# Inverting sums of exponentials between two block transposes in a two-layer cross-attention and feed-forward kernel

### What does this kernel compute?

```python
# layer 0: cross attention, experts; layer 1: cross attention, a magnitude of two products
x = x + L0_xattn(layernorm(x), ctx, ...)       # x 2048x256, ctx 1601x256, 16 heads of 16
x = x + L0_ffn(layernorm(x), ...)              # 2 shared and 8 routed experts, top 2
x = x + L1_xattn(layernorm(x), ctx, ...)
x = x + L1_ffn(layernorm(x), ...)              # sqrt(real^2 + imag^2)

# both attentions
score = einsum('bhqd,bhkd->bhqk', q, k) / sqrt(16)
alpha = softmax(score, axis=-1)                # exp(score) / sum of exp(score)
context = einsum('bhqk,bhkd->bhqd', alpha, v)
return context @ wo + bo
```

### What does the change do?

The inversion becomes a helper. A 32x32 block transpose brings the 32 partitions of a block into the free dimension, so that partition r of block n holds query 32n + r and one column in 32 holds its sum. These 16 columns (8 in a half of 256 queries) are inverted into a small tile, and a second block transpose, which reads each inverse 32 times, spreads them back over the 32 partitions. The memset, the shuffle and the wide reciprocal go. Two semaphore counts grow by one a unit or half.

```diff
+        inverse = sb("inverse", [P, CH // GROUP], F32)
...
+            def invert_sums(sums, into, b, signal, n):
+
+                blocks = sums.shape[1] // GROUP
+                by_query = into.rearrange("p (n r) -> p n r", r=GROUP)
+                nc.vector.transpose(into, sums).then_inc(signal, 1)
+                dve.wait_ge(signal, n + 1)
+                nc.vector.reciprocal(inverse[:, 0:blocks], by_query[:, :, HD * (1 - b)]).then_inc(signal, 1)
+                dve.wait_ge(signal, n + 2)
+                nc.vector.transpose(into, inverse[:, 0:blocks].unsqueeze(2).broadcast_to([P, blocks, GROUP])).then_inc(signal, 1)
+                dve.wait_ge(signal, n + 3)
...
             def finish(u):
...
-                nc.vector.memset(g.marker[:], 0.0)
-                nc.vector.stream_shuffle(spread, osum, [HD * (1 - b)] * GROUP).then_inc(chain_step, 1)
-                dve.wait_ge(chain_step, 3 * u + 1)
-                nc.vector.reciprocal(spread, spread).then_inc(chain_step, 1)
-                dve.wait_ge(chain_step, 3 * u + 2)
+                invert_sums(osum, spread, b, chain_step, 4 * u)
...
             def finish_halves():
...
-                    nc.vector.memset(g.marker[:], 0.0)
-                    nc.vector.stream_shuffle(spread[:, cols], osum[:, cols], [0] * GROUP).then_inc(tail_step, 1)
-                    dve.wait_ge(tail_step, done + 2)
-                    nc.vector.reciprocal(spread[:, cols], spread[:, cols]).then_inc(tail_step, 1)
-                    dve.wait_ge(tail_step, done + 3)
+                    invert_sums(osum[:, cols], spread[:, cols], 1, tail_step, done + 1)
```

More of the change, by code:

```diff
@@ L1106, in finish @@
                 dve.wait_ge(out_read, u + 1)
-                nc.vector.memset(g.marker[:], 0.0)
-                nc.vector.stream_shuffle(spread, osum, [HD * (1 - b)] * GROUP).then_inc(chain_step, 1)
-                dve.wait_ge(chain_step, 3 * u + 1)
-                nc.vector.reciprocal(spread, spread).then_inc(chain_step, 1)
-                dve.wait_ge(chain_step, 3 * u + 2)
+                invert_sums(osum, spread, b, chain_step, 4 * u)
                 nc.vector.scalar_tensor_tensor(osum if b else packed(c, i), osum, g.lanes[:, b:b + 1], spread,
                                                ALU.mult, ALU.mult).then_inc(chain_step, 1)
-                dve.wait_ge(chain_step, 3 * u + 3)
+                dve.wait_ge(chain_step, 4 * u + 4)
                 if b:
@@ L1358, in finish_halves @@
                     done += 1
-                    nc.vector.memset(g.marker[:], 0.0)
-                    nc.vector.stream_shuffle(spread[:, cols], osum[:, cols], [0] * GROUP).then_inc(tail_step, 1)
-                    dve.wait_ge(tail_step, done + 2)
-                    nc.vector.reciprocal(spread[:, cols], spread[:, cols]).then_inc(tail_step, 1)
-                    dve.wait_ge(tail_step, done + 3)
+                    invert_sums(osum[:, cols], spread[:, cols], 1, tail_step, done + 1)
                     nc.vector.scalar_tensor_tensor(osum[:, cols], osum[:, cols], g.lanes[:, 1:2], spread[:, cols],
                                                    ALU.mult, ALU.mult).then_inc(tail_step, 1)
-                    dve.wait_ge(tail_step, done + 4)
-                    done += 4
+                    dve.wait_ge(tail_step, done + 5)
+                    done += 5
                     nc.vector.scalar_tensor_tensor(hpk[:, 1, cols], hpk[:, 1, cols], bvp[:, 1:2], osum[:, cols], ALU.add, ALU.add).then_inc(hpk_done, 1)
```

### What does the profiler show before the change?

One profiled execution on the slowest core, in us unless ns is written; L12 is line 12 of the kernel. 1 busy time (PEld: TensorE's weight loads), 2 busy tenths in 40 slices (PEclk: granted clock), 3 DMA queues, 4 the chain that ended last, 5 costly groups with the idle time before them and its releaser, 6 DMA issues. The chain is left out here.

```text
span 1309.3 us, 43655 instructions
## 1 busy us (share of the span) xinstructions
PE 1174.6 (90%) x17942; PEld 581.8 (44%) x17942; DVE 757.7 (58%) x1660; ACT 1038.9 (79%) x1482; POOL 181.0 (14%) x223
## 2 busy tenths in 40 slices
PE   8888898898898999998999999878889999998994
PEld 5322232232222457667999999542223223222222
DVE  5336867767667686445666666654346445444446
ACT  3599999999999853542666666449999999999992
POOL 5111111110020110232000000243220000000000
PEclk9999999999999999999999999889999999999997
DMA  7237734534627151312343343222120000000001
GB/s 194 66 122 235 239 109 153 163 106 159 192 94 253 43 174 45 110 49 83 91 136 110 117 149 113 80 80 76 38 60 11 21 27 2 20 27 3 2 3 64
DMA packets 105952, 124.94 MB, mean 95 GB/s; under 512 B 24963, under 2 KB 88798, under 8 KB 105790
## 3 DMA queue, kind: packets, MB, share of 16 engines
q1 hardware_dynamic: 88368, 85.66, 21.1%
q0 software_dynamic: 9888, 29.76, 7.2%
q10 hardware_dynamic: 7534, 7.16, 1.8%
HBM read 70.27 MB, written 46.95 MB: 90 GB/s over the span
## 5 line engine op out<-in xcount | busy, mean ns | idle before, releaser
L861 ACT ACTIVATE prob<-banks 128x1024 f32<-128x1024 f32 (+1 forms) x832 | 772.6, 1049 | 12.5 <-PE banks L1592 8.9
L1607 PE MATMUL banks<-prob,v 64*32 64x512 f32 x6656 | 442.2, 592 | 0.6 <-ACT prob L861 0.6
L1592 PE MATMUL banks<-zone,kst 52*32 52x512 f16 x6528 | 336.7, 383 | 89.7 <-ACT prob L861 80.9
L1592 PEld LDWEIGHTS banks<-zone,kst 52*32 52x32 f16 x6528 | 92.7, 89 | 498.0 <-ACT prob L861 477.8
L1607 PEld LDWEIGHTS banks<-prob,v 64*32 64x32 f32 x6656 | 118.8, 106 | 21.7 <-ACT prob L861 2.4
L2224 PE MATMUL banks<-xsT_d,w 128*128 128x128 f16 x1776 | 124.7, 220 | 2.9 <-issue 2.9
L2224 PEld LDWEIGHTS banks<-xsT_d,w 128*128 128x128 f16 x1776 | 109.6, 98 | 12.0 <-issue 8.5
L2235 PE MATMUL banks<-w,hh 128*128 128x256 f16 x592 | 107.5, 274 | 0.0
L1110 DVE RECIPROCAL late<-late 128x512 f32<-128x512 f32 x31 | 103.9, 3353 | 1.1
L2031 DVE TENSOR_TENSOR hl<-hid,hh 128x128 f16<-128x128 f32 x296 | 83.2, 291 | 32.2 <-ACT hh L1962 24.6
L1958 ACT ACTIVATE hid<-banks,b 128x128 f32<-128x128 f32 x222 | 74.7, 369 | 26.2 <-PE banks L2224 20.6
(11 more groups left out here) (277 smaller groups left out, 1302.0 us busy)
## 6 DMA issues: line engine op xcount, KB each, us to landing
weight_parts<-late SPq DMA_DIRECT2D x54, 256.0 KB, 3.5
w<-weight_parts POOLq DMA_DIRECT2D x24, 512.0 KB, 3.9
late<-in_L_ffn_W_r SPq DMA_DIRECT2D x43, 256.0 KB, 4.3
weight_parts<-more SPq DMA_DIRECT2D x26, 256.0 KB, 3.5
zone<-q_parts SPq DMA_DIRECT2D x180, 32.0 KB
slot_rows<-late POOLq DMA_DIRECT2D x14, 384.0 KB, 4.5
more<-in_L_ffn_W_r SPq DMA_DIRECT2D x21, 256.0 KB, 4.1
xs_d<-slot_rows ACTq DMA_DIRECT2D x39, 128.0 KB
```

Of the source, the lines that this page charges most:

```text
L861: nc.scalar.activation(prob[0:m, t % P_RING, 2 * (n % 2):2 * (n % 2) + 2, :], score[G % S_RING][0:m, :, :], ACT.Exp, scale=0.25).then_inc( ...
L1592: last = nc.tensor.matmul(score[G % S_RING][j:j + wide, a, :], kst[stack, 2 * q + n % 2, t * P + j:t * P + j + wide], qst[stack, u % Q_RIN ...
L1607: last = nc.tensor.matmul(outp[u % 2][GROUP * j:GROUP * (j + 1), a, :], v[rows, t, u % NQ, j, :], prob[rows, (u * KT + t) % P_RING, j, :], ...
```

### How fast was the old version?

| | before |
|---|---|
| median of 3 runs | 1310.09 us |
| span of the profiled execution | 1309.3 us |
| ScalarE busy | 1038.9 us (79%) |
| TensorE matmul busy | 1174.6 us (90%) |
| VectorE busy | 757.7 us (58%) |
| GpSimd busy | 181.0 us (14%) |

### What was predicted before the run?

ScalarE's exponentials were taken to bound the kernel where `finish` runs. 1310.1 - 1.1 (kernel's end) - 0.2 (first attention's end), with a little weight on a faster projection, gave 1308.6 us, between 1307.3 and 1309.8.

### Faster or slower?

New time over old: 0.9984, so close to no change.

| | before | after |
|---|---|---|
| median of 20 runs each | 1309.08 us (1306.94 to 1311.95) | 1307.55 us (1305.0 to 1310.86) |
| ratio of after to before | | 0.9984, 95% interval 0.9977 to 0.9991 |
| span of the profiled execution | 1309.3 us | 1305.5 us |
| VectorE busy | 757.7 us | 683.3 us |
| ScalarE busy | 1038.9 us | 1038.6 us |

The change makes the kernel faster by 0.16%, 1.2 to 3.0 us by the interval. The two profiled executions stand 3.8 us apart, so about 2 us of that pair's difference must not be read as the change.

What follows compares the result with a forecast made beforehand.

Steps and rivals of the forecast that it cites:

- held likeliest: Whole kernel: a change within 0.2% had chance 0.77, faster by over 0.2% 0.17, slower by over 0.2% 0.06.
- 0.2 for a faster projection: Kernel's end: if the first projection ran faster after shorter idle time, up to 2.2 us would carry; given little weight.
- the term of the kernel's end: Last two halves: each sheds 1.1 us of VectorE, but only 1.1 us in all shortens the kernel.
- A unit sheds 2.4 us of VectorE: Every `finish`: reciprocal 3.35 us becomes 0.25 plus a 0.73 us transpose; some 74 us in all 31 units.
- That relief is slack: Both attentions: ScalarE busy 358.92 of 362 and 395.49 of 416 us, so VectorE's saving there is off the path.
- The end of the first attention gives 0.1 to 0.3 us: There TensorE is busy 27.95 of 29.00 us, expert products queued around the projection; earlier `finish` gains 0.1 to 0.3 us.
- Of 2.2 us at the kernel's end only the first half's 1.1 carries through: VectorE's next addition also needs the first projection, expected to keep its 3.9 us, so 1.1 us carries.
- Slower if a transpose costs as much a column as the reciprocal: At 3.35 us for 512 columns each half grows 1.4 us, the tail 2.8; time about 1313 us.

### Why was the prediction right or wrong?

The main cause of the measured 1.5 us (ratio 0.9984, interval 0.9977 to 0.9991) is the uncovered end of the kernel. There the last unit (512 queries of four heads) is finished in two halves of 256 queries while no exponential runs. With the new inversion in these halves alone the kernel had the same ratio, 0.9984 (0.9973 to 0.9994); with it in the 31 other units alone 0.9997 (0.9988 to 1.0006), no measurable change. From the table load behind the last exponential to the last 24 products it took 21.49 us in both profiled kernels with the old halves, and 19.67 to 20.72 in three with the new ones.

The prediction gave 1308.6 us, 1.5 below the 1310.1 it started from; the median is 1307.55, 1.5 below a kernel before that measured 1309.08 in the longer series, so the start was 1.0 too high. The time lies near the low end of the range of 1307.3 to 1309.8. By the ratio the gain is 2.1 us, more than forecast. The change is within 0.2%, as held likeliest, but it is a gain clear of noise and not an absence of one. That the size came out close is in part luck: the sum was 1.1 us at the kernel's end, 0.2 at the end of the first attention and 0.2 for a faster projection, and the profiles show 1.4 on average at the kernel's end and 0.0 in the first attention. The step that failed is the term of the kernel's end. Point by point:

- *A unit sheds 2.4 us of VectorE, priced by the line through two reciprocals and a transpose priced like a shuffle.* Right. 16 columns took 253 ns (0.25 forecast), a transpose 711 ns (0.73), VectorE's busy time fell from 757.7 to 683.3 us.
- *That relief is slack, since ScalarE's exponentials bound the loops.* Right for the change: late in the second attention ScalarE was busy 282.75 and 282.73 us of 285 while VectorE fell from 139.41 to 110.31. The reason given, VectorE's share of busy time, does not prove it. With two more wide reciprocals in each unit, 4.3 us more than before, VectorE was still busy only 309.41 of 362 us in the first attention, yet the kernel took 1335.74 us: TensorE waited up to 4.6 us for a projection's operand, and ScalarE's waits for scores there rose from 0.9 to 10.6 us. In one 20 us stretch with such a wait VectorE was busy 18.60 us. By these waits, what protects a late result is its distance to its reader, not the idle share of a whole attention.
- *The end of the first attention gives 0.1 to 0.3 us, as TensorE has other products queued around the projection.* Wrong: 0.0. From ScalarE's table load to the turning of the normalised rows it took 21.11 us before (438.03 to 459.14) and 21.11 after (438.89 to 460.00). TensorE went through its queued expert products and the projection without idle time until 0.9 us before the turning, so `finish` does not set that stretch.
- *Of 2.2 us at the kernel's end only the first half's 1.1 carries through, as the next addition also needs a projection that keeps its length of 3.9 us (3.75 in the trace).* This is the step that failed, in the size of its term. The saving up to the last wave products (the 24 near the kernel's end) was 1.82 us in the profile of the changed kernel, 1.49 with more work in the loops and 0.77 with the halves alone, three executions of the same code there: 1.4 us on average, against 21.49 us in both profiles with the old halves. The projection did not keep its length: it took 2.95 us where the granted clock averaged 0.64, 3.42 where it averaged 0.55, and 3.75 where it was 0.50 throughout. With the old halves this length was hidden: it was 3.75 us in one profile and 3.35 in the other, and VectorE's second half ended last in both. With the new halves the projection ends last unless the clock is high. When six filling products held it at 2.4 GHz the projection took 1.96 us, the stretch was 19.34 us, and putting the second half alone back made it 20.42, so the second half's 1.08 us arrived whole. The forecast named this case with "up to 2.2 us" and gave it too little weight. Its reason, the shorter idle time, is not shown: TensorE's idle time ahead of the projection shrank from 4.51 to 3.44 us, but after the same 3.44 us the projection started at the low clock in two profiles and above it in two. The first half's 1.1 us also had something to lose: with the halves alone the second projection ran partly at 1.2 GHz too, and 1.16 us of gain at the first addition became 0.77 at the second.
- *Slower if a transpose costs as much a column as the reciprocal.* It didn't: 711 ns at 512 columns, against 3353.

The pair of profiles shows 3.8 us, and about 2.0 of it cannot be laid to the change. 0.6 us lies before the last exponential, where the kernel with the new halves alone, so with the old inversion in its loops, was another 4.0 us sooner. That part is itself a sum of larger differences: in the second attention the profile of before took 408.78 us and the one with the halves alone 404.31 from table load to table load, with the same code, and one stretch of the experts, again between two table loads, took 355.28 to 355.67 us in five profiles with the new inversion in the loops, 353.40 and 353.73 in the two with the old one. Those five had a granted clock of 0.59 to 0.67 over the first 3.9 us of it, the two others 1.00; but an eighth profile, with the new inversion and more work in the loops, had 1.00 too and took 353.30 us. Whether the change brings this fall on, and what gives its cost back, is open. 1.3 us lies in the 24 last wave products, 8.01 and 6.70 us at granted clocks of 0.66 and 0.79. Over eight profiles they take 6.67 to 8.01 us: 7.31 with the old halves and the new loops, 7.99 with the new halves and more work in the loops. That the change shifts this part on average was neither shown nor excluded; the interval of the whole time, 1.2 to 3.0 us, leaves room for up to 1.6 beyond the 1.4.

The Trainium skill, "Vector Engine (DVE) Microarchitecture Reference", section "The reshape front-end and per-opcode configuration", says that the transpose sustains one element per cycle per lane. Here it cost (711 - 446) / 256 = 1.04 ns a column, and as a whole no more than the shuffle, 711 and 727 ns. The Trainium skill, "VectorE: DVE Perf Modes", section "First, the fixed hardware budget", describes the reciprocal as a hardware divide with a repeat count of 8. No run here shows the repeats; the trace shows that it cost (3353 - 1753) / 256 = 6.25 ns a column, against (727 - 430) / 256 = 1.16 for the shuffle.

### What carries over to other kernels?

An operation that costs several times as much a column as moving the data (here 6.25 ns against 1.16) should run on distinct values only, and two block transposes are a cheap way to get at them: 1.68 us instead of 4.08. But price the gain where nothing covers the engine, here 2 of 33 calls, and then ask at which clock the work behind it will run. For the covered calls compare when the result is there with when its reader comes up in the reader's order of work; busy shares over a long stretch tell of neither the gain nor the risk. And ask what was hidden behind the work that gets shorter: here a projection of 3.35 to 3.75 us, which then set the end.

### What did the runs show of the hardware?

- A 32x32 block transpose of 128x512 f32 took 711 ns, and the same when it read 16 values per partition 32 times each with a stride of zero; 128x256 took 446 and 445 ns. A reciprocal reading one column in 32 of 512 took 253 ns, on the line through the dense ones (0.153 + 16 x 0.00625 = 0.253 us).
- After TensorE's last attention product the granted clock was still 1.00 over the idle 3.44 us in one execution of the changed kernel and fell to 0.50 within the projection behind it; in the kernel with the halves alone and in the one with the second half old, idle for the same 3.44 us, the projection was at 0.50 from its start. The same idle time had different effects from one execution to the next, and the stretch to the last 24 products came out at 19.67 and 20.72 us with the same code in it.
- Behind the same 2.0 us of idle time at the start of the experts the granted clock averaged 0.63 over 3.9 us in the changed kernel and 1.00 in the kernel before, for the same products.
